# Seven value products through the output weights on TensorE, with a new order of the attention stages

## The chip, the cores and the metric

The program runs on one core of a Trainium2 chip. The metric is the device time of one execution in microseconds (us), lower is better. A core has TensorE (PE: matmuls and transposes; its weight loads are listed as PEld), VectorE (DVE), ScalarE (ACT), GpSimd (POOL) and SyncE (SP, which only issues transfers here). Each engine runs its own instruction list strictly in the order written, and engines wait for each other on semaphores.

## The reference

One pre-norm transformer block on x of shape (4, 1024, 128), so 4096 tokens: windowed attention, then a mixture of experts with two of eight experts per token.

```python
x = x + attn(layernorm(x));  x = x + ffn(layernorm(x))
# attn: 16 heads of 8, a window of 7 positions around each token
scores = einsum('bhld,bhlwd->bhlw', Q, Kw) / sqrt(8);  attn = softmax(scores)
fw = attn * conn;  fw = fw / (fw.sum(-1) + 1e-9)      # conn: a small network per head
out = einsum('bhlw,bhlwd->bhld', fw, Vw);  return out @ wo.T + bo
# ffn: softmax gate, top 2 of 8, h = silu(x@w1[e]) * (x@w3[e]), sum of weight * (h@w2[e])
```

## The kernel before, in words

The 4096 tokens are cut into eight chunks of 512 tokens (c = 0..7). Attention and the gate run over the chunks as a software pipeline; then a routing table is built, and the experts run over 71 slots of 128 tokens each. All data is 32-bit.

The stages of one chunk, in the order of its data: `ln1` (DVE statistics, POOL the inverse root, ACT the scaling), `turn` (PE transposes into `ps_tr`, ACT copies to `xnT`), `project` (three PE matmuls for K, Q, V into two banks `ps_proj`, ACT copies out), `qk` (elementwise query times shifted key for the seven window positions into `prod`: positions 0 to 3 by two DVE instructions, 4 to 6 by POOL), `score` (PE sums each head of `prod`, first the four DVE positions, then the three of POOL; ACT copies to `scoresT`), `turn_scores` (PE), `softmax_a` (DVE: maximum and subtraction), `exp` (ACT), `weigh` (POOL: times `conn`), `softmax_b` (DVE: sum, reciprocal, product), `turn_fw` (PE; ACT copies to `fwT`), `spread_pair` (PE spreads the head weights over channels for two positions at a time into `ps_pair`, which holds one pair), `pvs` (DVE: times the shifted values, into the four slots of `pv`), `out_unit` (PE: one slot times the output weights, four 128x128 matmuls summed into the bank `ps_att`), `residual` (DVE), `ln2` (DVE, POOL, ACT into `x2n`), `turn2` and `choose` (PE: gate logits), `gate` (DVE: top two), `gap_out` (ACT), `weights` (DVE), `weight_2` (POOL), and the store of the rows by SP.

Seven positions make four pairs, (0,1), (2,3), (4,5) and (6). Before the change POOL adds the two products of pair 0 and of pair 1 (`add`, L423 to L426), so that five units go through the output weights per chunk: two sums, and positions 4, 5, 6 singly (`UNITS`, L306).

`STEPS` (L291) sets the order. In step i every engine runs the same loop body, a hand-written list of `on(stage, i + lead, ...)`; `on` skips chunks outside 0 to 7. The lead says by how many chunks a stage runs ahead: in step i chunk i is in `spread_pair`, `pvs` and `out_unit`, chunk i+1 in the softmax, chunk i+2 in `qk` and `score`, chunk i+4 in `project`, chunk i-2 in the gate. Expert weights are loaded meanwhile into four buffers by SP, rounded by ACT (`w_hi_out`) and completed by POOL (`split_w`); SP's `load_w(n)` waits for split n-3, and the store of a chunk's rows stands behind two such loads in SP's list. From c = 2 on, ACT's `ln2` waits until the rows of chunk c-2 are stored, as they share a buffer.

## Time and profile before

| | |
|---|---|
| three runs | 492.60, 493.73, 496.71 us, median 493.73 |
| profiled execution | 492.6 us, span 490.6 us |
| granted TensorE clock, mean | 0.856 |
| busy | PE 394.5 us (80%), DVE 262.0 (53%), ACT 207.6 (42%), POOL 283.3 (58%) |
| chain that ended last | PE 66%, DVE 18%, DMA 5%, issue 5%, POOL 3%, ACT 2% |

The span has four stretches: the pipeline's filling up to 46.0 us, where the first `spread_pair` starts; the eight steps 0 to 7, to 216.3 us; the gate of the last chunks and the routing table, to 254.7 us, where the first gather of the experts starts; then the experts and the store. The change touches the first three. Read the waits of PE within 46 to 217 us first, then PE's order of work there with the idle time in brackets, then the granted clock of the same stretch (1.00 is 2.4 GHz, 0.50 is 1.2 GHz, and it takes these two levels only).

### The profile page before, as it was taken

Reading aid. Unit: us, or ns where it says so; the run is one execution under the profiler, and the core shown is the slowest. Engines: PE = TensorE matmul, PEld = TensorE weight load, DVE = VectorE, ACT = ScalarE, POOL = GpSimd, SP = SyncE. Lnnn points to the kernel's source line nnn. Section 1 sums busy time; section 2 is a strip of 40 time slices with the busy share of each in tenths; the row PEclk is TensorE's granted clock in tenths of the full one; section 3 lists DMA queues with packets and bytes.
Section 4 is the critical chain, followed back from the end, with each engine's and each line's share of the span. In section 5 each row is a group of like instructions: output and inputs, shape, how many; then the busy total and the mean of one; then the engine's idle time right before and its main releaser. Section 6 shows DMA issues by size and latency. Waiting matters only on the chain.

```text
span 490.6 us, 7822 instructions
## 1 busy us (share of the span) xinstructions
PE 394.5 (80%) x2210; PEld 289.7 (59%) x2210; DVE 262.0 (53%) x770; ACT 207.6 (42%) x440; POOL 283.3 (58%) x321
## 2 busy tenths in 40 slices
PE   6567897897959597872339999999999999999900
PEld 2222453553725264652227888888888888788800
DVE  4465737658282837454974454545445444444335
ACT  3655243524131313123843555555555555555500
POOL 3439849667463735520863766666676766667410
PEclk9898778997595878695557999999999999999965
DMA  5472010020201001001001111111111111111169
GB/s 165 121 210 91 8 43 1 0 66 1 64 1 39 27 25 41 23 22 44 1 7 28 50 45 50 48 46 51 44 48 48 48 50 44 45 44 50 33 205 319
DMA packets 26966, 28.15 MB, mean 57 GB/s; under 512 B 3680, under 2 KB 21472, under 8 KB 26928
## 3 DMA queue, kind: packets, MB, share of 16 engines
q1 hardware_dynamic: 21536, 17.48, 12.2%
q0 software_dynamic: 4544, 9.39, 7.1%
q10 hardware_dynamic: 848, 0.80, 0.6%
q8 instruction: 21, 0.34, 0.3%
q14 instruction: 17, 0.14, 0.1%
HBM read 18.71 MB, written 8.95 MB: 56 GB/s over the span
## 4 chain that ended last, share of the span: by engine, by line
PE 66%; DVE 18%; DMA 5%; issue 5%; POOL 3%; ACT 2%; SPq 1%; ACTq 0%; DVEq 0%; POOLq 0%
PE ps_att L1130 12%; PE ps_att L1040 9%; PE ps_pair L1025 7%; PE ps_fw L1121 6%; PE ps_score L979 4%; DVE attn_mem L726 4%; PE ps_proj L1112 3%; PE ps_pair L1112 3%; PE ps_proj L1114 3%; PE ps_pair L1113 3%; PE ps_proj L1113 3%; PE ps_pair L1114 3%; DVE attn_mem L873 2%; DVE values L795 2%; PE ps_fw L1013 2%
## 5 line engine op out<-in xcount | busy, mean ns | idle before, releaser
L480 POOL DMA_INDIRECT parts<-values,slot_meta x71 | 70.2, 988 | 51.2 <-ACT values L639 50.3
L473 POOL DMA_INDIRECT xn_mem<-token_rows,slot_meta x71 | 69.5, 978 | 27.3 <-issue 21.0
L924 DVE TENSOR_TENSOR soft_b<-soft_a,ps_pair 128x512 f32<-128x512 f32 x71 | 48.8, 688 | 54.1 <-ACT soft_a L626 48.4
L1130 PE MATMUL ps_att<-w_sb,hidT 128*128 x568 | 75.2, 275 | 0.6 <-ACT values L639 0.5
L795 DVE TENSOR_TENSOR values<-ps_pair,attn_mem 128x1024 f32<-128x1024 f32 (+1 forms) x32 | 34.8, 1088 | 69.7 <-PE ps_pair L1025 65.6
L1130 PEld LDWEIGHTS ps_att<-w_sb,hidT 128*128 128x128 f32 x568 | 69.0, 192 | 0.9 <-issue 0.9
L626 ACT ACTIVATE soft_a<-ps_proj 128x512 f32<-128x512 f32 x71 | 42.5, 598 | 45.0 <-PE ps_proj L1114 45.0
L632 ACT COPY hidT<-ps_fw 128x512 f32<-128x512 f32 x71 | 41.6, 586 | 38.4 <-PE ps_fw L1121 38.2
L1040 PEld LDWEIGHTS ps_att<-wo_sb,values 128*128 128x128 f32 x320 | 48.8, 239 | 13.7 <-issue 7.1
L1040 PE MATMUL ps_att<-wo_sb,values 128*128 128x128 f32 x320 | 53.1, 331 | 0.0
L1025 PE MATMUL ps_pair<-fwT,spread 32*128 32x512 f32 x112 | 44.0, 752 | 5.3 <-DVE values L795 5.3
L904 DVE CAST x_hi<-ps_tr 128x128 fp32r<-128x128 f32 x71 | 20.7, 292 | 50.4 <-PE ps_tr L1097 50.4
L1121 PE MATMUL ps_fw<-ident,soft_b 128*128 128x128 f32 x284 | 42.5, 272 | 0.0
L1121 PEld LDWEIGHTS ps_fw<-ident,soft_b 128*128 128x128 f32 x284 | 35.4, 140 | 9.7
L979 PE MATMUL ps_score<-attn_mem,heads 128*32 128x512 f32 x112 | 22.9, 795 | 20.5 <-DVE attn_mem L726 20.5
L426 POOL TENSOR_TENSOR values<-values 128x512 f32<-128x512 f32 x16 | 27.2, 1701 | 17.4 <-DVE values L795 17.4
L639 ACT ACTIVATE values<-ps_att,coef 128x128 f32<-128x128 f32 x71 | 26.1, 368 | 23.1 <-PE ps_att L1130 23.1
L1112 PE MATMUL ps_proj<-w_hi,x_hi 128*128 x71 | 34.7, 488 | 0.0
L967 PE MATMUL ps_proj<-xnT,wqkv 128*128 128x512 f32 x48 | 25.3, 646 | 7.3 <-ACT attn_mem L543 5.3
L420 POOL TENSOR_TENSOR attn_mem<-attn_mem 128x512 f32<-128x512 f32 x24 | 28.7, 1210 | 3.2 <-PE ps_score L979 1.8
L1112 PE MATMUL ps_pair<-w_hi,x_hi 128*128 x71 | 28.7, 404 | 0.0
L1113 PE MATMUL ps_pair<-w_lo,x_hi 128*128 x71 | 28.5, 402 | 0.0
(142 smaller groups left out, 676.4 us busy)
## 6 DMA issues: line engine op xcount, KB each, us to landing
w_raw_mem<-in_w SPq DMA_DIRECT2D x16, 256.0 KB, 3.6
attn_mem<-parts SPq DMA_DIRECT2D x8, 512.0 KB, 7.4
token_rows<-x2n SPq DMA_DIRECT2D x8, 260.0 KB, 3.6
x_tok<-in_x SPq DMA_DIRECT2D x8, 256.0 KB, 3.5
out_y<-x_tok SPq DMA_DIRECT2D x8, 256.0 KB, 5.3
xn_mem<-token_rows,slot_meta POOLq DMA_INDIRECT x71, 2.6
parts<-values,slot_meta POOLq DMA_INDIRECT x71, 2.3
w_raw_mem<-in_conn ACTq DMA_DIRECT2D x1, 504.9 KB, 4.1
```

Source lines behind the costliest of these rows:

```text
L473: nc.gpsimd.indirect_dma_start(out=xg[r], out_offset=None, in_=token_rows[:, :], in_offset=bass.IndirectOffsetOnAxis(ap=slot_meta[:, s, 0: ...
L480: nc.gpsimd.indirect_dma_start(out=parts[:, :], out_offset=bass.IndirectOffsetOnAxis(ap=slot_meta[:, s, 2:3].bitcast(U32), axis=0), in_=y[ ...
L626: nc.scalar.activation(sil[:, r % 2, :], ps_gate[r % 2][:], ACT.Silu).then_inc(silu_done, 1)
L795: nc.vector.tensor_tensor(pv[:, slot:slot + len(js), :], ps_pair[:, 0:len(js), :], windows(valsT, c, js), ALU.mult).then_inc(pv_ready, 1)
L924: nc.vector.tensor_tensor(hid[:, r % 2, :], sil[:, r % 2, :], ps_up[r % 2], ALU.mult).then_inc(hid_ready, 1)
L979: last = nc.tensor.matmul(ps_score[at * 2 * H:(at + 1) * 2 * H, :], heads[:, odd:odd + 2 * H], prod[:, j, :], start=(odd == 0), stop=(odd ...
L1025: last = nc.tensor.matmul(ps_pair[:, k, :], spread[rows, odd, :], fwT[rows, :], start=True, stop=True, tile_position=(at * 2 * H, 0))
L1040: last = nc.tensor.matmul(ps_att[:, t * D:(t + 1) * D], pv[:, UNITS[u], t * P:(t + 1) * P], wo_sb[:], start=(u == 0 and t == 0), stop=(u = ...
L1112: nc.tensor.matmul(dst[r % 2], x_hi[:, r % 2, :], hi, start=True, stop=False)
L1113: nc.tensor.matmul(dst[r % 2], x_hi[:, r % 2, :], lo, start=False, stop=False)
L1121: last = nc.tensor.transpose(ps_hid[:, j * P:(j + 1) * P], hid[:, r % 2, j * P:(j + 1) * P], ident[:])
L1130: last = nc.tensor.matmul(ps_y[:, 0:D], hidT[:, r % 2, j * P:(j + 1) * P], w2_sb[:, bass.ds(e, 1), j, :].rearrange("p a d -> p (a d)"), st ...
```

## The change

Seven units go through the output weights, one for each slot as `pvs` writes it, so `add` and its semaphore are gone from POOL, and a unit waits for its own pair alone. The four slots of `pv` come free by units: pair 0 of a chunk needs units 4 and 5 of the chunk before, pair 1 needs unit 6 of it, pair 2 needs units 0 and 1, pair 3 units 2 and 3. Units 5 and 6 of a chunk run at the start of the next step. The one loop body becomes three lists per engine, for steps -9 to -1, 0 to 5, and 6 to 11. DVE's and POOL's `qk` lead by three chunks where they led by two (PE's `score` still leads by two), POOL's `add_bias` by four where it led by one.

```diff
-        STEPS = range(-6, NC + 2)
+        FILL = range(-9, 0)
+        STEADY = range(6)
+        DRAIN = range(6, NC + 4)
-        UNITS = [0, 2, 0, 1, 2]
+        UNITS = [0, 1, 2, 3, 0, 1, 2]
```

On POOL the sums go, and a step of the middle list reads so:

```diff
-            def add(c, n):
-
-                pool.wait_ge(pv_ready, len(PAIRS) * c + n + 1)
-                nc.gpsimd.tensor_tensor(pv[:, 2 * n, :], pv[:, 2 * n, :], pv[:, 2 * n + 1, :], ALU.add).then_inc(sums_ready, 1)
-
...
+            for i in STEADY:
+                on(weight_2, i - 2)
+                on(qk, i + 3, 4)
+                on(ln1, i + 6)
+                on(qk, i + 3, 5)
+                on(weigh, i + 2)
+                on(split_w, i - 1, 1)
+                on(ln2, i)
+                on(qk, i + 3, 6)
+                on(add_bias, i + 4)
+                on(split_w, i, 0)
```

On ACT, parts of the first list and all of the middle one:

```diff
+            for i in FILL:
+                on(ln2, i - 1)
...
+                on(ln1, i + 5)
...
+                on(exp, i + 1)
...
+                on(qkv_out, i + 4)
+                on(x2nT_out, i - 2)
+                on(fwT_out, i + 1)
+                on(xnT_out, i + 5)
+                on(scoresT_out, i + 2)
...
+            for i in STEADY:
+                on(qkv_out, i + 4)
+                on(w_hi_out, i - 1)
+                on(exp, i + 1)
+                on(x2nT_out, i - 2)
+                on(ln1, i + 5)
+                on(ln2, i - 1)
+                on(fwT_out, i + 1)
+                on(scoresT_out, i + 2)
+                on(xnT_out, i + 5)
+                on(gap_out, i - 2)
```

On DVE, the unit that `pvs` waits for, and the middle list:

```diff
-                    at = len(UNITS) * c + [-1, 0, 1, 2][pair]
+                    at = len(UNITS) * c + [-1, 0, 2, 4][pair]
...
+            for i in STEADY:
                 on(pvs, i, 0)
                 on(residual, i - 1)
+                on(softmax_a, i + 1)
+                on(pvs, i, 1)
                 on(ln2, i - 1)
...
+                on(softmax_b, i + 1)
+                on(ln1, i + 7)
+                on(pvs, i, 2)
+                on(gate, i - 2)
+                on(pvs, i, 3)
+                on(qk, i + 3, 0)
+                on(qk, i + 3, 1)
+                on(choices, i - 2)
+                on(weights, i - 2)
```

On PE, the wait of a unit:

```diff
-                if u < 2:
-                    pe.wait_ge(sums_ready, 2 * c + u + 1)
-                elif u < 4:
-                    pe.wait_ge(pv_ready, len(PAIRS) * c + 3)
-                else:
-                    pe.wait_ge(pv_ready, len(PAIRS) * (c + 1))
+                pe.wait_ge(pv_ready, len(PAIRS) * c + u // 2 + 1)
```

Within the diff the lists of the other steps hold the same stages in other orders. Three places show the new order as it is built; the names are those of the stages above, and L1040 in the kernel before is L1100 in the changed one.

On PE, one step in the middle of the loop, from `spread_pair` of pair 1 on. Before (L979 is `score`, L1025 `spread_pair`, L999 `turn2`, L1013 `choose`, L1007 `turn_fw`, L957 `turn`, L1040 `out_unit`):

```order
L1025 MATMUL ps_pair<-fwT,spread 128x512 x2
L999 MATMUL ps_fw<-ident,x2n 128x128 x4
L1040 MATMUL ps_att<-wo_sb,values 128x128 x4
L979 MATMUL ps_score<-attn_mem,heads 32x512 x4
L1025 MATMUL ps_pair<-fwT,spread 128x512 x2
L1013 MATMUL ps_fw<-gw_sb,x2nT 128x8 x4
L1040 MATMUL ps_att<-wo_sb,values 128x128 x4
L1007 MATMUL ps_fw<-ident,soft_b 112x128 x4
L1025 MATMUL ps_pair<-fwT,spread 128x512
L957 MATMUL ps_tr<-ident,xn_mem 128x128 x4
L979 MATMUL ps_score<-attn_mem,heads 32x512 x3
L1040 MATMUL ps_att<-wo_sb,values 128x128 x12
```

The same stretch in the changed kernel (L1044 `score`, L1090 `spread_pair`, L1078 `choose`, L1022 `turn`, L1072 `turn_fw`, L1100 `out_unit`):

```order
L1090 MATMUL ps_pair<-fwT,spread 128x512 x2
L1100 MATMUL ps_att<-wo_sb,values 128x128 x8
L1090 MATMUL ps_pair<-fwT,spread 128x512 x2
L1078 MATMUL ps_fw<-gw_sb,x2nT 128x8 x4
L1100 MATMUL ps_att<-wo_sb,values 128x128 x4
L1044 MATMUL ps_score<-attn_mem,heads 32x512 x4
L1100 MATMUL ps_att<-wo_sb,values 128x128 x4
L1022 MATMUL ps_tr<-ident,xn_mem 128x128 x4
L1072 MATMUL ps_fw<-ident,soft_b 112x128 x4
L1044 MATMUL ps_score<-attn_mem,heads 32x512 x3
L1090 MATMUL ps_pair<-fwT,spread 128x512
L1100 MATMUL ps_att<-wo_sb,values 128x128 x8
```

The units moved apart: no run of three stands behind the second score, `turn_fw` stands behind the first score, and the last row here holds unit 4 and, of the next step, unit 5.

On DVE, the same step. Before (L726 is `qk`, L737 and L740 `softmax_a`, L795 `pvs`, L746 to L750 `softmax_b`), from `ln2` on:

```order
L706 BN_STATS stats<-x_tok 128x6 x4
L709 BN_AGGR moments<-stats 128x2 x4
L726 TENSOR_TENSOR attn_mem<-attn_mem 128x1024
L737 TENSOR_REDUCE top_score<-ps_tr 128x64
L740 TENSOR_TENSOR soft_a<-ps_tr,top_score 128x448
L795 TENSOR_TENSOR values<-ps_pair,attn_mem 128x1024
L726 TENSOR_TENSOR attn_mem<-attn_mem 128x1024
L746 TENSOR_REDUCE denom<-soft_b 128x64
L747 RECIPROCAL ps_tr<-denom 128x64
L750 TENSOR_TENSOR soft_b<-soft_a,ps_tr 128x448
L795 TENSOR_TENSOR values<-ps_pair,attn_mem 128x1024
```

In the changed kernel (L772 and L775 `softmax_a`, L781 to L785 `softmax_b`, L761 `qk`, L830 `pvs`):

```order
L772 TENSOR_REDUCE top_score<-ps_tr 128x64
L775 TENSOR_TENSOR soft_a<-ps_tr,top_score 128x448
L830 TENSOR_TENSOR values<-ps_pair,attn_mem 128x1024
L741 BN_STATS stats<-x_tok 128x6 x4
L744 BN_AGGR moments<-stats 128x2 x4
L781 TENSOR_REDUCE denom<-soft_b 128x64
L782 RECIPROCAL ps_tr<-denom 128x64
L785 TENSOR_TENSOR soft_b<-soft_a,ps_tr 128x448
L830 TENSOR_TENSOR values<-ps_pair,attn_mem 128x1024
L792 TENSOR_TENSOR logit<-ps_fw,gb_sb 128x32
L798 MAX best<-logit 128x8 x4
L802 MAX_INDEX best_at<-best,logit 128x8 x4
```

Both `qk` products left the softmax's stretch and now stand behind the step's last `pvs`, for the score of the next step.

On POOL, one step without `ln1`. Before, from the first `add` on (L426 `add`, L380 to L387 `ln2`, L395 `weigh`, L420 `qk`, L431 `weight_2`, L406 `add_bias`, L436 `split_w`):

```order
L426 TENSOR_TENSOR values<-values 128x512
L380 TENSOR_SCALAR moments<-moments 128x4
L381 TENSOR_SCALAR moments<-moments 128x4
L384 TENSOR_TENSOR moments<-moments,neg_half 128x4
L387 TENSOR_TENSOR moments<-moments 128x4
L395 TENSOR_TENSOR soft_b<-soft_a,conn 128x448
L426 TENSOR_TENSOR values<-values 128x512
L420 TENSOR_TENSOR attn_mem<-attn_mem 128x512 x2
L431 TENSOR_TENSOR x2n<-gap_exp,x2n 128x4
L406 TENSOR_TENSOR x_tok<-x_tok,bo_sb 128x512
L436 TENSOR_TENSOR w_lo<-w_raw_mem,w_hi 128x512 x2
L420 TENSOR_TENSOR attn_mem<-attn_mem 128x512
```

In the changed kernel (L427 `weight_2`, L421 `qk`, L396 `weigh`, L432 `split_w`, L381 to L388 `ln2`, L407 `add_bias`):

```order
L427 TENSOR_TENSOR x2n<-gap_exp,x2n 128x4
L421 TENSOR_TENSOR attn_mem<-attn_mem 128x512 x2
L396 TENSOR_TENSOR soft_b<-soft_a,conn 128x448
L432 TENSOR_TENSOR w_lo<-w_raw_mem,w_hi 128x512
L381 TENSOR_SCALAR moments<-moments 128x4
L382 TENSOR_SCALAR moments<-moments 128x4
L385 TENSOR_TENSOR moments<-moments,neg_half 128x4
L388 TENSOR_TENSOR moments<-moments 128x4
L421 TENSOR_TENSOR attn_mem<-attn_mem 128x512
L407 TENSOR_TENSOR x_tok<-x_tok,bo_sb 128x512
L432 TENSOR_TENSOR w_lo<-w_raw_mem,w_hi 128x512
```

`weigh` now stands behind `weight_2` and two `qk` products, and the two splits of a chunk's weights stand in two different steps.

## Rows read from the trace of the kernel before

**Rows 1.** The page: busy time, share of the span and count per engine.

```profile
PE 394.5 (80%) x2210; PEld 289.7 (59%) x2210; DVE 262.0 (53%) x770; ACT 207.6 (42%) x440; POOL 283.3 (58%) x321
```

**Rows 2.** Waits of PE, 46 to 217 us: total us, times, longest us.

```profile
PE ps_score L979 <- DVE attn_mem L726: 19.3, 6, 4.5
PE ps_pair L1025 <- DVE values L795: 5.3, 5, 1.6
```

**Rows 3.** Timeline, PE, 88 to 110 us: start us, us, what [idle before <-releaser].

```profile
88.80 1.13 PE L1025 MATMUL ps_pair<-fwT,spread 32*128 32x512 f32 x4
89.86 3.00 PE L967 MATMUL ps_proj<-xnT,wqkv 128*128 128x512 f32 x6
...
98.37 1.07 PE L979 MATMUL ps_score<-attn_mem,heads 128*32 128x512 f32 x8 [2.59 <-DVE attn_mem L726]
...
103.90 0.66 PE L957 MATMUL ps_tr<-ident,xn_mem 128*128 128x128 f32 x4
...
105.47 2.94 PE L1040 MATMUL ps_att<-wo_sb,values 128*128 128x128 f32 x24
108.35 1.13 PE L1025 MATMUL ps_pair<-fwT,spread 32*128 32x512 f32 x4
```

**Rows 4.** Windows, PE, all of the eight steps: us, busy, granted clock, DMA, GB/s.

```profile
83.20:117.40 34.20, 29.54 (x165) 1.00 0.09 24
117.40:134.30 16.90, 16.37 (x59) 0.50 0.19 47
...
sum 170.30, PE 145.17; mean PE 9.68
```

**Rows 5.** Windows, PE: the sum over the seven stretches at half clock alone.

```profile
sum 67.10, PE 64.68; mean PE 9.24
```

**Rows 6.** Timeline, PE, 115 to 135 us, at half clock.

```profile
117.93 1.93 PE L979 MATMUL ps_score<-attn_mem,heads 128*32 128x512 f32 x8 [2.59 <-DVE attn_mem L726]
...
123.53 2.06 PE L1040 MATMUL ps_att<-wo_sb,values 128*128 128x128 f32 x8
...
130.22 4.99 PE L1040 MATMUL ps_att<-wo_sb,values 128*128 128x128 f32 x24
```

**Rows 7.** Groups by line up to 265 us: busy us, mean ns | idle before <-releasers.

```profile
L1040 PE MATMUL ps_att<-wo_sb,values 128*128 128x128 f32 x320 | 53.1, 331 | 0.0
...
L426 POOL TENSOR_TENSOR values<-values 128x512 f32<-128x512 f32 x16 | 27.2, 1701 | 17.4 <-DVE values L795 17.4
```

**Rows 8.** Timeline, DVE and POOL in the softmax, 94 to 101 us.

```profile
94.80 0.62 DVE L740 TENSOR_TENSOR soft_a<-ps_tr,top_score 128x448 f32<-128x448 f32 x1
...
95.34 1.21 DVE L795 TENSOR_TENSOR values<-ps_pair,attn_mem 128x1024 f32<-128x1024 f32 x1
...
96.11 1.13 POOL L395 TENSOR_TENSOR soft_b<-soft_a,conn 128x448 f32<-128x448 f32 x1 [0.19 <-ACT soft_a L555]
96.47 1.85 DVE L726 TENSOR_TENSOR attn_mem<-attn_mem 128x1024 f32<-128x1024 f32 x1
97.19 2.27 POOL L426 TENSOR_TENSOR values<-values 128x512 f32<-128x512 f32 x1
...
99.82 0.62 DVE L750 TENSOR_TENSOR soft_b<-soft_a,ps_tr 128x448 f32<-128x448 f32 x1
```

**Rows 9.** Timeline, the filling, 30 to 41 us.

```profile
30.32 1.06 PE L979 MATMUL ps_score<-attn_mem,heads 128*32 128x512 f32 x6
...
33.38 0.56 ACT L549 COPY hidT<-ps_score 112x512 f32<-112x512 f32 x1
...
36.67 1.37 POOL L395 TENSOR_TENSOR soft_b<-soft_a,conn 128x448 f32<-128x448 f32 x1 [3.83 <-ACT soft_a L555]
...
40.24 0.89 DVE L746 TENSOR_REDUCE denom<-soft_b 128x64 f32<-128x448 f32 x1
```

**Rows 10.** Timeline, POOL, the gate's second weight, 104 to 106 us.

```profile
104.92 0.21 POOL L431 TENSOR_TENSOR x2n<-gap_exp,x2n 128x4 f32<-128x4 f32 x1 [3.17 <-DVE x2n L785]
```

**Rows 11.** The page's DMA issues: KB each, median us to landing.

```profile
token_rows<-x2n SPq DMA_DIRECT2D x8, 260.0 KB, 3.6
```

More of the change, by code:

```diff
@@ L828, in _ @@
                 on(weights, i - 2)
[L829 to L839 removed]
+                on(ln1, i + 7)
             dve.wait_ge(counted, 1)
@@ L1052, in _ @@
                 if i == -4:
                     connect()
+                on(spread_pair, i, 1)
+                on(spread_pair, i, 0)
+                on(out_unit, i, 1)
+                on(out_unit, i, 3)
+                on(out_unit, i - 1, 5)
+                on(score, i + 2, range(FIRSTS))
+                on(spread_pair, i, 2)
+                on(turn_fw, i + 1)
+                on(turn, i + 5)
+                on(turn2, i - 2)
+                on(score, i + 2, range(FIRSTS, WIN))
                 if i == -3:
@@ L1055, in _ @@
                     turn_conn()
+                on(choose, i - 2)
+            for i in STEADY:
+                on(out_unit, i - 1, 5)
+                on(spread_pair, i, 0)
+                on(out_unit, i - 1, 6)
+                on(turn2, i - 2)
+                on(project, i + 4)
+                on(turn_scores, i + 1)
                 on(spread_pair, i, 1)
-                on(turn2, i - 2)
                 on(out_unit, i, 0)
-                on(score, i + 2, range(FIRSTS))
+                on(out_unit, i, 1)
@@ L1060, in _ @@
                 on(spread_pair, i, 2)
                 on(choose, i - 2)
+                on(out_unit, i, 2)
+                on(score, i + 2, range(FIRSTS))
+                on(out_unit, i, 3)
+                on(turn, i + 5)
+                on(turn_fw, i + 1)
+                on(score, i + 2, range(FIRSTS, WIN))
+                on(spread_pair, i, 3)
+                on(out_unit, i, 4)
+            for i in DRAIN:
+                on(out_unit, i - 1, 5)
+                on(spread_pair, i, 0)
+                on(out_unit, i - 1, 6)
+                on(score, i + 2, range(FIRSTS))
+                on(turn2, i - 2)
+                on(turn_scores, i + 1)
+                on(spread_pair, i, 1)
+                on(project, i + 4)
+                on(turn, i + 5)
+                on(out_unit, i, 0)
@@ L1062, in _ @@
                 on(out_unit, i, 1)
-                on(turn_fw, i + 1)
-                on(spread_pair, i, 3)
-                on(turn, i + 5)
-                on(score, i + 2, range(FIRSTS, WIN))
+                on(spread_pair, i, 2)
+                on(choose, i - 2)
                 on(out_unit, i, 2)
                 on(out_unit, i, 3)
+                on(spread_pair, i, 3)
                 on(out_unit, i, 4)
+                on(turn_fw, i + 1)
+                on(score, i + 2, range(FIRSTS, WIN))
```

133 lines of the change are left out of this document (79 added, 54 removed).

## The prediction

> **What bounds the kernel now.** I read the page's busy times first, then the waits of PE in the attention loop, then PE's timeline there, then the granted clock of the same stretch. PE is the busiest engine, POOL the second [rows 1]. In the loop (46.0 to 216.3 us, eight steps, 170.3 us) PE is busy for 145.17 us [rows 4], so it idles 25.1. Of this 19.3 us stand before the first half of `score`, released each time by DVE's `qk`, and 5.3 before `spread_pair`, released by `pvs` [rows 2]. One step shows why: the `qk` of pair 1 starts on DVE at 96.47, behind the softmax and a `pvs`, takes 1.85 us beside POOL's sum, and PE's score starts as it ends, after 2.59 us of idling [rows 3, 8]. The idle time is only half of the loss. After the same 2.59 us one step later the granted clock is 0.50 (1.2 GHz), and it stays so for 16.9 us [rows 4, 6]. Seven such stretches add up to 67.1 us with 64.68 us of PE's busy time [rows 5]. That the clock is the cost can be read from one instruction group: eight matmul rows of a unit take 2.06 us at half clock [rows 6], three units in a run at full clock 108.35 - 105.47 = 2.88 us, so 0.96 each [rows 3]. At full clock the loop's work would be 145.17 - 64.68 / 2 = 112.8 us. The 170.3 us are therefore 112.8 of work, 32.3 lost to the clock and 25.1 of idle time. Neither POOL nor DVE is full in it; what they do late is what costs.
>
> **The change part by part.**
>
> *POOL's sums go.* Sixteen sums, 27.2 us busy [rows 7]. POOL waited 17.4 us for DVE ahead of them, and PE did not wait for them in the loop [rows 2], so this alone gives nothing; what it gives is the `qk` of 1.85 us no longer beside a sum of 2.27 us [rows 8], which is not PE's wait any more anyway. Zero.
>
> *PE gets two more units a chunk.* 16 units by 0.96 us are 15.4 us at full clock. The bounds are the unit at half clock, 2.06 us, so 33.0; the mean before, 53.1 us / 40 units = 1.33 [rows 7], would give 21.2. I take 15.4 and charge the half clock separately, below. The work becomes 112.8 + 15.4 = 128.2 us.
>
> *`qk` moves one step ahead.* Score of chunk i+2 now needs products that DVE wrote at the end of the step before, so the 19.3 us go. What is late next? I followed one full step by the new lists, from unit 5 of the chunk before at 0, with PE's durations at full clock. PE needs 16.96 us (19.55 from spread to spread, less 2.59 [rows 3]) plus 2 x 0.96, so 18.9. `spread_pair` of pair 0 ends at 2.1, its `pvs` at 3.4, `turn_scores` at 6.9. Then comes DVE's chain: `softmax_a` from 7.0 to 8.3, `pvs` 1.2 more to 9.5, `ln2` to 10.8. Beside it ACT's exponential and POOL's `weigh` are done 2.4 us after the subtraction's start (94.80 to 97.24 [rows 8]), and 10.2 at the latest if ACT's weight rounding stands ahead, so `softmax_b`, which ends at 100.44 with a product of 0.62 [rows 8] and takes about 2.2 in all, runs to 13.0, `ln1` to 14.2, `pvs` of pair 2 to 15.4, and the gate's first read to 15.6. PE reaches `turn_fw`, which needs that read and `softmax_b`, at 15.4: it waits 0.2 to 0.5 us. All other waits of PE have over half a microsecond of slack. In steps 4 and 5 neither `project` (3.00) nor `turn` (0.66) is left [rows 3], PE needs about 15.5, and the same walk gives 0.5 to 1.5 us of waiting; steps 6 and 7 about 1 each. Eight steps together: 6 us of idle time where there were 25.1. This is the sum's softest term. It is bounded below by 2 (the wait for the gate's read alone) and above by 12 (twice the walk).
>
> *The clock.* The half clock follows idle time, as ahead of the score at 117.93 [rows 6]. With idle pieces of at most about 1.5 us, spread over the steps, I keep two stretches of mean length (67.1 / 7 = 9.6 [rows 5]), some 20 us, which lose 10; an estimate between the ends. Bounds: none, and 35 us, which lose 17.5. The Trainium skill ("TensorE: Matmul & The Clock Gate", Part 1) says of the clock that "the default state is throttled, and activity releases the throttle". By it a PE that never idles would lose nothing here, and the loop would be 134 us. The trace does not go that far: from 117.93 to 130.22 us PE worked without a gap and stayed at 0.50 [rows 4, 6]. So I keep the 10.
>
> The loop is then 128.2 + 6 + 10 = 144.2 us, against 170.3: **-26.1**.
>
> *The filling.* ACT copies the first scores out at 33.38 although PE ended them at 31.38, since a layer norm stood ahead; and DVE starts `softmax_b` at 40.24 although `weigh` ended at 38.04, since two `qk` and a layer norm stood ahead [rows 9]. The new lists put both copies of data first: up to 2.0 + 2.2 = 4.2 us. POOL now runs `weigh` ahead of the next three products, so the following score comes later; I take 3.0, bounds 0 and 4.2. The earlier part of the filling issues the same PE work in the same order; ACT's first small activation now waits for `conn` ahead of the first layer norm, but ACT waited for the second layer norm anyway, so nothing.
>
> *The end.* From the last unit to the routing table the chain (residual, statistics, layer norm, gate, weight) has the same instructions: zero, and if a list order costs there, it is about 1 us. Units 5 and 6 of the last chunk are in the 15.4.
>
> *Moves that I cost at nothing.* `add_bias` three chunks earlier on POOL waits for the small loads in the filling, with POOL's next layer norm queued behind it; ACT wants that one about a microsecond later still. SP's list is unchanged, but its loads wait for splits that now come a step later (first of the rivals). The experts after 254.7 us are the same instructions.
>
> **Sum.** 492.6 (the profiled execution) - 26.1 - 3.0 = 463.5. That execution stands 1.1 us below the median of the three, so I predict **464**.
>
> **The rivals.**
>
> 1. *The store becomes the wait* (471 to 484, chance 0.12). `split_w` of the second half now stands behind `weigh`, SP's load waits for it, the store of a chunk's rows stands behind the load, and ACT's `ln2` two chunks later waits for the store's 3.6 us [rows 11]; `fwT_out` and with it the next `spread_pair` stand behind `ln2` on ACT. In the walk the store lands just in time at 18.9 us a step and about 1 us late at 15.5. If the load ahead delays the landing by 2 us, steps 3 to 6 idle 2 to 3 us each. Idle 12 and half clock 35: 128.2 + 12 + 17.5 = 157.7, so 480 less up to 9.
>
> 2. *All goes as the lists mean* (448 to 457, chance 0.15). Idle 2, no half clock, filling 4.2: 492.6 - 40.1 - 4.2 = 448. For it speaks the stretch from 83.2 to 117.4 us, all at full clock despite a 2.59 us wait in it [rows 3, 4]; against it the 16.9 us that follow.
>
> 3. *The clock stays as it was* (about 490, chance 0.09). If the same share of PE's busy time falls at half clock (64.68 / 145.17 = 0.446), the busy time is 128.2 / (1 - 0.223) = 165.0, plus 6: the loop is 171 us, and only the filling is won. For it: some work at half clock did not bring the clock back before; against: the share followed the idle time.
>
> 4. *A new ring of waits, and slower* (509, chance 0.06). POOL's `weigh` stands behind `weight_2`, which waits for DVE's `weights`, which waits for `gap_out`, ACT's last work of a step; queued behind `weight_2` are two `qk` products, a layer norm and `weigh`, and for `weigh` wait `softmax_b`, `turn_fw` and the next spread. POOL already idled 3.17 us for this `weights` [rows 10], where nothing urgent stood behind it. In the walk `weigh` has 1.6 us of slack at DVE. If the ring is longer than PE's step by the 25.1 us that PE idled before (3.1 a step), the clock falls as before, and 165.0 + 25.1 = 190.1: +19.8 - 3.0. It is slower than before from about 1.8 us of idling a step on. The Trainium skill ("Perfetto Trace Analysis", Identifying the Most-Contended Engine) advises to relieve the engine with the highest occupancy first, and this change loads it further; by that rule alone the time would rise by the 21.2 us above, to 514. The same section warns that matmul busy time is a poor measure for TensorE, and the trace bears that out: 32.3 us of PE's busy time are the clock's. So this stays the least likely.
>
> **How the numbers follow.** The forecast (457 to 471) gets 0.58, the rivals 0.12, 0.15, 0.09 and 0.06. The range 449 to 482 takes the forecast whole and nearly all of rivals 1 and 2, some 0.83. A difference of 1% (4.9 us) is about what a measurement of this kernel can tell from none. Faster by more than that: 0.58 + 0.12 + 0.15 = 0.85; within it: 0.09; slower: 0.06.
>
> **What would show it.** In the changed profile: no wait of PE's score on `qk` in the loop; PE's idle time from the first spread to the last unit 2 to 12 us, its largest part before `turn_fw` or `spread_pair`; steps 2 and 3 at about 19 to 19.5 us, 4 and 5 at 15.5 to 17; half-clock stretches of 0 to 35 us in the loop; first spread at 42 to 44 us. It would be wrong if ACT's `ln2` is released by the store (rival 1), if POOL's `weigh` starts behind a late `weight_2` (rival 4), or if the half clock covers 50 us or more of an otherwise unbroken loop (rival 3).

## The result and the profile after

The changed kernel takes **445.9 us** (median of four runs, 444.9 to 446.3); the kernel before, run beside it, 494.9 us (492.6 to 496.7). The ratio is 0.901, with a 95% interval of 0.896 to 0.905; ratios here and below leave out slow runs, those more than 1.5% above the fastest of the same kernel. The prediction was 464 us with a range of 449 to 482: the direction and the place of the gain were right, its size was not. The time lies 3 us below the range.

The page of the changed kernel, busy time per engine and the granted clock of TensorE in 40 slices of the span (tenths of full speed):

```profile
PE 378.0 (85%) x2338; PEld 285.9 (64%) x2338; DVE 258.5 (58%) x770; ACT 206.7 (47%) x440; POOL 257.1 (58%) x305
...
PEclk9699999999999998555799999999999999999955
```

PE has 128 matmul rows more than in [rows 1] (16 units of eight rows) and is busy for 16.5 us less. Counted from 1, slices 4 to 15 and the first third of slice 16 hold the attention loop. Slices 4 to 15 are at 9, and the 8 of slice 16 comes from what follows the loop: the busy time that went is half clock.

The loop of the changed kernel in windows, all engines: us, then busy time and count of each engine, granted clock, DMA share, GB/s. Shown are steps 2 and 4 and the sum of the eight steps.

```profile
74.19:92.96 18.77, 18.77 (x116) 11.65 (x115) 12.52 (x34) 8.86 (x20) 9.89 (x12) 1.00 0.10 29
...
111.29:126.88 15.59, 15.59 (x106) 10.21 (x105) 12.59 (x36) 5.84 (x16) 10.02 (x12) 1.00 0.15 52
...
sum 130.07, PE 129.38 PEld 83.02 DVE 91.95 ACT 52.93 POOL 73.25; mean PE 16.17 PEld 10.38 DVE 11.49 ACT 6.62 POOL 9.16
```

The row that answers to the sum in [rows 4] is the last: eight steps in 130.07 us, 129.38 of them busy, where there were 170.3 and 145.17. Steps 0 to 6 are now as long as PE's own work in them, to the hundredth; only step 7 has idle time. The waits of PE in the loop are a single row (us in total, times, longest), in the place of the two in [rows 2]:

```profile
PE ps_fw L1064 <- ACT x2n L526: 0.7, 1, 0.7
```

The rest of the gain is in the filling. Timeline of PE of the kernel before, and then of the changed kernel, from `turn_fw` of chunk 0 to the first spread:

```profile
42.43 1.10 PE L1007 MATMUL ps_fw<-ident,soft_b 128*112 128x128 f32 x4 [2.19 <-DVE soft_b L750]
...
46.01 1.13 PE L1025 MATMUL ps_pair<-fwT,spread 32*128 32x512 f32 x4
```

```profile
38.20 0.65 PE L1072 MATMUL ps_fw<-ident,soft_b 128*112 128x128 f32 x4 [0.92 <-DVE soft_b L785]
...
40.26 1.13 PE L1090 MATMUL ps_pair<-fwT,spread 32*128 32x512 f32 x4
```

The first spread comes 5.75 us earlier. `turn_fw` starts 4.23 us earlier, which is the order. Between it and the spread 1.52 us more are won, because the matmuls of that stretch run at full clock: its first four take 0.65 us and not 1.10. Before, the granted clock was 0.50 from 42.4 to 45.8 us.

Against the prediction's sum, from the profiled executions (492.6 before, 446.1 after): idle time 0.7 instead of 6 (-5.3), half clock none instead of 20 us (-10), filling -5.75 instead of -3.0 (-2.75), work 129.4 instead of 128.2 (+1.2). 463.5 less these 16.85 is 446.65, about 0.5 us above the measured 446.1.

### The profile page after: what moved, and what is told of

Its sections match the earlier page's. It is cut to its first block, busy times and chain, and to the rows that moved or that the text cites. A ratio compares the mean times of both kernels' runs of the same rounds, so it can differ in the third digit from the quotient of the medians.

```text
span 444.2 us, 8062 instructions
## 1 busy us (share of the span) xinstructions
PE 378.0 (85%) x2338; PEld 285.9 (64%) x2338; DVE 258.5 (58%) x770; ACT 206.7 (47%) x440; POOL 257.1 (58%) x305
## 3 DMA queue, kind: packets, MB, share of 16 engines
q1 hardware_dynamic: 21536, 17.48, 13.3%
## 4 chain that ended last, share of the span: by engine, by line
PE 44%; POOL 22%; issue 11%; DVE 10%; DMA 7%; ACT 3%; SPq 1%; ACTq 0%; POOLq 0%; DVEq 0%
PE ps_att L1100 11%; POOL parts L496 10%; POOL xn_mem L489 10%; PE ps_pair L1090 7%; PE ps_att L1229 4%; PE ps_proj L1032 4%; PE ps_score L1044 3%; DVE attn_mem L938 3%; DMA xn_mem<-token_rows,slot_meta 2%; PE ps_fw L1220 2%; DMA attn_mem<-parts 2%; PE ps_fw L1078 2%; PE ps_proj L1211 1%; PE ps_pair L1211 1%; PE ps_pair L1212 1%
## 5 line engine op out<-in xcount | busy, mean ns | idle before, releaser
L1100 PEld LDWEIGHTS ps_att<-wo_sb,values 128*128 128x128 f32 x448 | 52.9, 191 | 24.0 <-issue 20.6
L1100 PE MATMUL ps_att<-wo_sb,values 128*128 128x128 f32 x448 | 59.9, 283 | 0.0
L830 DVE TENSOR_TENSOR values<-ps_pair,attn_mem 128x1024 f32<-128x1024 f32 (+1 forms) x32 | 34.7, 1085 | 22.5 <-PE ps_pair L1090 22.2
L1090 PE MATMUL ps_pair<-fwT,spread 32*128 32x512 f32 x112 | 36.0, 640 | 0.0
L421 POOL TENSOR_TENSOR attn_mem<-attn_mem 128x512 f32<-128x512 f32 x24 | 28.6, 1206 | 4.0 <-PE ps_score L1044 2.6
L1032 PE MATMUL ps_proj<-xnT,wqkv 128*128 128x512 f32 x48 | 26.4, 676 | 5.1 <-ACT attn_mem L559 3.1
L1213 PE MATMUL ps_pair<-w_hi,x_lo 128*128 x71 | 28.3, 399 | 0.0
L1212 PE MATMUL ps_proj<-w_lo,x_hi 128*128 x71 | 28.3, 398 | 0.0
```

The costliest lines, as they stand in the source:

```text
L1032: nc.tensor.matmul(ps_proj[n % 2][:], wqkv[:, j, :], xnT[:], start=True, stop=True).then_inc(projected, 1)
L1090: last = nc.tensor.matmul(ps_pair[:, k, :], spread[rows, odd, :], fwT[rows, :], start=True, stop=True, tile_position=(at * 2 * H, 0))
L1100: last = nc.tensor.matmul(ps_att[:, t * D:(t + 1) * D], pv[:, UNITS[u], t * P:(t + 1) * P], wo_sb[:], start=(u == 0 and t == 0), stop=(u = ...
L1212: nc.tensor.matmul(dst[r % 2], x_hi[:, r % 2, :], lo, start=False, stop=False)
```

## The experiments

The theories. **A**, the prediction's: PE's idle time and the half clock behind it are the cost, and each microsecond of waiting costs about as much again in clock. **B**: the sums on POOL were the brake. **C**: the half clock belongs to a sort of work, whatever PE's waits. **D**, formed after the first runs: the half clock depends on the length of the single wait or on its place in the step.

This table is worked out from the profiled execution of each kernel. The loop runs from the first spread to the end of the last unit (0.2 us later than the prediction's end); idle is the loop less PE's busy time; half clock is the time at 1.2 GHz, added up from windows of a microsecond; work is the loop less idle time and less half of the busy time at half clock. In six runs the profiled execution is the longest of the four: old order with seven units (480.9 us), filler (474.9), qk ahead only (463.7), new order with five units (451.8), three passes (475.6) and two passes at pair 1 (471.9). Their rows show the mechanism, and the median the size.

| kernel | median us (lowest to highest) | first spread | loop | idle | half clock | work |
|---|---|---|---|---|---|---|
| before | 494.9 (492.6-496.7) | 46.0 | 170.5 | 25.1 | 68.3 | 112.5 |
| changed | 445.9 (444.9-446.3) | 40.3 | 130.1 | 0.7 | 0 | 129.4 |
| old order, seven units | 478.1 (475.3-480.9) | 44.4 | 161.3 | 17.1 | 34.4 | 127.8 |
| filler | 466.4 (461.2-474.9) | 43.9 | 156.3 | 15.5 | 30.7 | 125.6 |
| qk ahead only | 461.4 (459.7-463.7) | 44.4 | 143.4 | 12.4 | 34.1 | 114.8 |
| qk ahead, seven units | 457.2 (455.7-459.8) | 44.2 | 135.3 | 3.8 | 6.8 | 128.1 |
| new order, qk late | 463.7 (461.7-466.6) | 51.9 | 136.1 | 4.2 | 3.4 | 130.2 |
| new order, five units | 450.1 (446.1-451.8) | 40.3 | 136.2 | 11.3 | 20.5 | 115.4 |
| two passes at pair 2 | 453.2 (451.9-455.2) | 39.3 | 137.1 | 6.9 | 0 | 130.2 |
| three passes at pair 2 | 470.8 (467.8-475.6) | 39.1 | 160.4 | 13.1 | 37.5 | 129.1 |
| two passes at pair 1 | 468.0 (464.3-471.9) | 39.8 | 156.8 | 11.2 | 34.1 | 128.7 |
| new order, six units | 441.1 (440.2-442.9) | 38.9 | 126.8 | 4.0 | 0 | 122.8 |
| six units, choose early | 438.6 (437.8-443.8) | 38.9 | 124.2 | 2.0 | 0 | 122.2 |
| five units, mended | 461.2 (460.6-461.6) | 40.2 | 146.7 | 19.8 | 27.3 | 114.2 |

### Seven units alone, in the old order

```diff
-        UNITS = [0, 2, 0, 1, 2]
+        UNITS = [0, 1, 2, 3, 0, 1, 2]
...
-                on(add, i, 0)
...
-                on(add, i, 1)
...
                 on(out_unit, i, 0)
+                on(out_unit, i, 1)
                 on(score, i + 2, range(FIRSTS))
...
+                on(out_unit, i, 2)
+                on(out_unit, i, 3)
                 on(turn_fw, i + 1)
```

> The kernel before with seven products and no POOL sums, all engines in the old order. Idle time and clock decide (theory A): 16 more units of 0.96 us on PE, the stalls ahead of score stay because DVE's qk still stands a step late, and the clock falls behind them as before: 494.9 + 15 to 21 = 510 to 516 us; down to 500 if the later steps hide a part. The sums on POOL were the brake (theory B): the qk on DVE no longer runs beside a sum, the stalls shrink by half or more, 446 to 470 us.

Measured: 478.1 us, ratio 0.967 (0.960 to 0.974), so faster than before in spite of 15 us more work, and between the two theories. PE's largest wait in the loop, and the stall that answers to the 2.59 us of [rows 3]; then, on DVE, the `qk` that ends it, and POOL beside it:

```profile
PE ps_score L971 <- DVE attn_mem L718: 12.4, 6, 3.6
```

```profile
92.35 1.06 PE L971 MATMUL ps_score<-attn_mem,heads 128*32 128x512 f32 x8 [1.70 <-DVE attn_mem L718]
```

```profile
90.44 1.86 DVE L718 TENSOR_TENSOR attn_mem<-attn_mem 128x1024 f32<-128x1024 f32 x1
```

```profile
91.18 3.32 POOL L419 TENSOR_TENSOR attn_mem<-attn_mem 128x512 f32<-128x512 f32 x2
```

The `qk` is as slow as beside a sum (1.86 us against 1.85 in [rows 8]), and POOL's own two `qk` products now run where the sum ran. With POOL on small work only, the same instruction took 1.20 us (at 93.03 in the kernel before). So B's gain is not there: taking the sums away did not free this `qk`. The stall is shorter by 0.89 us, and so are four of the five others, by 0.88 or 0.89 (2.13 became 1.25, 3.00 became 2.11, 2.59 became 1.71, the last 4.51 became 3.62): one unit more now stands ahead of the score, 0.96 us by the prediction's price, and its work fills the wait. Theory A had charged all 16 units in full; those that fall into idle time cost nothing, and the shorter waits halve the time at half clock.

### Filling the stall with idle work

The three matmuls write into the bank that the score then overwrites.

```diff
-                    pe.wait_ge(qk_ready, 2 * (c + 1))
                     if c:
                         pe.wait_ge(scoresT_ready, c)
+                    if c >= 2:
+                        for n in range(3):
+                            nc.tensor.matmul(ps_score[:, 0:3 * P], ident[:], wqkv[:].rearrange("p a n -> p (a n)"), start=True, stop=True,
+                                             skip_group_check=True)
+                    pe.wait_ge(qk_ready, 2 * (c + 1))
```

> The kernel before, with three matmuls that write nothing of use (each 128x384, about 0.73 us at full clock) ahead of the wait for qk in each score from chunk 2 on: 13 us more work for PE, in time in which it idles. A (the clock follows PE's idle time): the stalls still last as long, but hold work, so the half clock behind them goes in whole or part: of 32 us lost, 15 to 30 come back, 465 to 480 us. C (the half clock belongs to the sort of work, as some of it ran without a gap and stayed slow): nothing comes back, 492 to 500 us.

Measured: 466.4 us, ratio 0.942 (0.933 to 0.951). One filler and the score behind it:

```profile
88.84 2.10 PE L976 MATMUL ps_score<-wqkv,ident 128*128 128x384 f32 x6
91.60 1.06 PE L983 MATMUL ps_score<-attn_mem,heads 128*32 128x512 f32 x8 [0.66 <-DVE attn_mem L726]
```

Nothing became ready earlier; the 2.76 us before the score only hold 2.1 us of useless work. The kernel is 28 us faster, and the time at half clock fell from 68.3 to 30.7 us in the longest of the runs. C falls: the same work runs at full clock when PE does not stand before it.

### Moving qk alone

```diff
-                if i >= 0:
-                    on(qk, i + 2, 0)
...
-                on(qk, i + 2, 1)
+                if i < 0:
+                    on(qk, i + 2, 1)
...
                 on(pvs, i, 3)
+                if i >= -1:
+                    on(qk, i + 3, 0)
+                    on(qk, i + 3, 1)
```

> The kernel before, with only DVE's two qk products moved from the step of their score to the end of the step before; sums, units and all else stay. A: the 19.3 us ahead of score go, and most of the 32 us of half clock behind them: 441 to 462 us, near or below the changed kernel, which has 15 us more PE work. B (the sums on POOL are the brake): 480 to 495 us. If the order of the other stages is needed too: between, 462 to 480 us, with a new wait of PE named in the trace.

Measured: 461.4 us, ratio 0.934 (0.928 to 0.940): A, near the upper end. The stall ahead of `score` is gone, and these are the waits of PE in the loop now:

```profile
PE ps_pair L1027 <- DVE values L795: 6.7, 8, 1.6
PE ps_fw L1009 <- DVE logit L757: 3.4, 4, 1.1
PE ps_att L1042 <- POOL values L426: 2.0, 3, 1.5
```

Two thirds of the change's gain come from these two products. What is left are waits of the old order, and one of them is for a sum on POOL. No wait is longer than 1.6 us now, and still 34.1 us of the loop are at half clock.

### qk ahead and seven units, the rest in the old order

The edits of the first and the third experiment together, in their main lines:

```diff
+        UNITS = [0, 1, 2, 3, 0, 1, 2]
...
-                on(add, i, 0)
-                on(add, i, 1)
...
+                if i >= -1:
+                    on(qk, i + 3, 0)
+                    on(qk, i + 3, 1)
```

> The kernel before with the two simple parts of the change alone, seven units without POOL sums and DVE's qk at the end of the step before; every other stage stays in the old order. Work of PE 127.8 us as in the changed kernel. If the rest of the rewriting is worth only the filling (4 us): 448 to 452 us. If the old order keeps waits of its own (spread behind pvs, turn_fw behind the gate's read, 12 us with five units, less here because two more units stand between): idle time 4 to 9 us, as much again from the clock, 456 to 466 us.

Measured: 457.2 us, ratio 0.934 (0.928 to 0.941). The ratio is that of the run before, as the kernel before, run beside each, took 491.3 us here and 494.3 there; so the 4 us between the two medians are not shown by the ratios. In the profiled loops the two units more a chunk cost 13.3 us of work against the run before and give back 8.6 of idle time and 12.8 of clock (loop less idle time and work is 16.2 us there and 3.4 here). One of the four waits that are left, with the four small transposes ahead of it, and what follows; then the same place one step later:

```profile
116.73 0.60 PE L983 MATMUL ps_tr<-ident,hidT 112*128 112x112 f32 x4
118.13 1.13 PE L1019 MATMUL ps_pair<-fwT,spread 32*128 32x512 f32 x4 [0.80 <-DVE values L787]
119.18 1.12 PE L993 MATMUL ps_fw<-ident,x2n 128*128 128x128 f32 x4
...
135.89 1.13 PE L1019 MATMUL ps_pair<-fwT,spread 32*128 32x512 f32 x4 [0.79 <-DVE values L787]
136.95 0.66 PE L993 MATMUL ps_fw<-ident,x2n 128*128 128x128 f32 x4
```

The four transposes of L993 take 1.12 us behind the wait of 0.80 us, and 0.66, at full clock, behind the one of 0.79. A third such wait, 0.80 us at 152.35, was again followed by half clock. In the changed kernel a unit stands between the first and the second spread, and two between the second and the third, so that `pvs` is done when PE asks. That, with the filling (44.2 to 40.3), is what the rest of the rewriting is worth: 11 us by the medians, 9.5 between the profiled executions.

### The new order with the POOL sums

```diff
-        UNITS = [0, 1, 2, 3, 0, 1, 2]
+        UNITS = [0, 2, 0, 1, 2]
...
+                on(add, i + 1, 0)
                 on(ln1, i + 6)
                 on(qk, i + 3, 5)
                 on(weigh, i + 2)
+                on(add, i + 1, 1)
```

> The changed kernel's orders, with the five units and the sums on POOL as before. A: the order is what won, so nearly all of the gain stays; PE has 15.4 us less to do, so 430 to 450 us, with some idle time coming back because DVE's and ACT's chains do not get shorter with PE's work (at most 446 unless that idle time brings the half clock back). B: the sums are the brake, 480 to 495 us.

Measured: 450.1 us, ratio 0.910 (0.902 to 0.917): nearly all of the gain without the change's first half, as A has it. But it is 4 us slower than the changed kernel, though PE has 14 us less to do. The two ratios' intervals overlap, so the 4 us are at the edge of what these runs can tell; that the 14 us bring nothing is clear. The waits of PE in the loop:

```profile
PE ps_score L1056 <- POOL attn_mem L422: 4.8, 5, 1.4
PE ps_pair L1102 <- DVE values L842: 3.0, 8, 0.5
PE ps_att L1117 <- POOL values L428: 2.1, 1, 2.1
```

The sums push POOL's last `qk` product behind the score that needs it, and shorter work on PE leaves `pvs` uncovered. In the profiled executions these waits, with 20 us at half clock, cost more than the units.

### The new order with qk late

```diff
-                on(qk, i + 3, 1)
+                on(qk, i + 2, 1)
...
                 on(residual, i - 1)
+                on(qk, i + 2, 0)
                 on(softmax_a, i + 1)
                 on(pvs, i, 1)
+                on(qk, i + 2, 1)
...
-                on(qk, i + 3, 0)
-                on(qk, i + 3, 1)
```

> The changed kernel with DVE's two qk products alone put back to the step of their score (one behind residual, one behind the pvs of pair 1); units, POOL and all other orders stay. A (the stall ahead of score is what cost): PE waits again for qk, 1.5 to 2.5 us in each of six steps, and the clock falls behind some of these waits: 445.9 + 10 to 16 of idle time + 5 to 16 of clock = 460 to 478 us. If the rest of the new order carries the gain: 446 to 452 us.

Measured: 463.7 us, ratio 0.946 (0.939 to 0.954). The time is in A's interval for another reason than A gave. In the loop PE never waits for `qk`: in the new order the first half of `score` stands behind `choose` and a unit, late enough for a `qk` of the same step. Two thirds of the loss are in the filling, whose list has the second `qk` near the end of a step (the first edit above):

```profile
46.57 1.94 PE L1044 MATMUL ps_score<-attn_mem,heads 128*32 128x512 f32 x8 [6.43 <-DVE attn_mem L761]
```

The first spread comes at 51.9 instead of 40.3. The loop is 6 us longer: 3.5 us more of waits, most of them for DVE's gate and `pvs`, which come later now, and 3.4 us at half clock. So the stall of the kernel before has two cures in this change, the earlier product and the later score, and either one is enough in the loop.

### The idle time that the prediction expected

The prediction's walk had a layer norm's statistics on DVE between `softmax_b` and the `pvs` of pair 2 in each step. The changed kernel, DVE in step 2, and PE's `turn_fw`, which needs the gate's first read (L792):

```profile
85.06 0.62 DVE L785 TENSOR_TENSOR soft_b<-soft_a,ps_tr 128x448 f32<-128x448 f32 x1
85.60 1.22 DVE L830 TENSOR_TENSOR values<-ps_pair,attn_mem 128x1024 f32<-128x1024 f32 x1
86.73 0.18 DVE L792 TENSOR_TENSOR logit<-ps_fw,gb_sb 128x32 f32<-128x32 f32 x1
```

```profile
88.41 0.60 PE L1072 MATMUL ps_fw<-ident,soft_b 128*112 128x128 f32 x4
```

The `pvs` follows the softmax at once. The list has `ln1` of chunk i + 7 there, and there are eight chunks, so after step 0 that entry is empty. PE has 1.50 us of slack at `turn_fw` (1.06 in step 4), not a wait of 0.2 to 0.5. The next run puts two such passes in, one more than the walk had, to make the idle time that was predicted.

```diff
+            def more():
+                for n in range(2):
+                    for t in range(NT):
+                        last = nc.vector.bn_stats(extra_stats[:, t, :], ident[:])
+                    link(last)
+                    for t in range(NT):
+                        last = nc.vector.bn_aggr(extra_moments[:, t, :], extra_stats[:, t, :])
+                    link(last)
...
                 on(softmax_b, i + 1)
                 on(ln1, i + 7)
+                if i >= 1:
+                    more()
                 on(pvs, i, 2)
```

> The changed kernel, with two more passes of layer-norm statistics on DVE (of no use, 1.25 us each) between softmax_b and the pvs of pair 2 in steps 1 to 5, the place where the prediction's walk had one such pass that the program does not have there. PE's turn_fw has 1.1 to 1.5 us of slack there now, so it should wait about 1.0 to 1.4 us in each of the five steps, 5 to 7 us together, which is the idle time that was predicted for the change. A (idle time in small pieces brings the half clock too, about as much as itself): 455 to 465 us. If pieces of about a microsecond do not lower the clock: 450 to 453 us. If the slack is larger than thought: 446 to 448 us.

Measured: 453.2 us, ratio 0.925 (0.918 to 0.932). Two of the four waits ahead of `turn_fw`, and the loop as one window of PE:

```profile
109.26 0.62 PE L1086 MATMUL ps_fw<-ident,soft_b 128*112 128x128 f32 x4 [1.55 <-DVE logit L792]
...
126.60 0.62 PE L1086 MATMUL ps_fw<-ident,soft_b 128*112 128x128 f32 x4 [1.57 <-DVE logit L792]
```

```profile
39.28:176.33 137.05, 130.19 (x813) 1.00 0.14 39
```

Idle time 6.9 us, about the 6 of the prediction, and the time is 7.3 us above the changed kernel's: mostly the idle time itself and no clock. So the clock's 10 us were a second error, apart from the first. The two passes take 2.63 us together (105.16 to 107.79 on DVE). The four waits at `turn_fw`, 1.14 to 1.57 us, would be at most 0.26 us each with a single pass: by this estimate the one pass that the walk counted would make under 1 us of waiting there, and not 6.

### Longer waits, and the same pass elsewhere

Three passes in the same place:

```diff
-                for n in range(2):
+                for n in range(3):
```

> As the run with two more passes of statistics on DVE ahead of the pvs of pair 2 (PE idle 1.1 to 1.6 us ahead of turn_fw, 6.9 us in all, no half clock), now with three: PE waits 2.4 to 2.8 us in each of steps 2 to 5, about 13 us in all, as long as the stalls of the kernel before (2.1 to 4.5 us), but in another place of the step. If the length of a single wait decides over the clock: half-clock stretches behind two or more of the waits, 463 to 475 us. If the place decides (theory D: waits between the small instructions, spread_pair, turn and choose, lower it, and waits among the matmuls of score and the units do not): no half clock, 458 to 461 us.

Measured: 470.8 us, ratio 0.950 (0.942 to 0.958). PE at one of the waits:

```profile
138.06 0.82 PE L1086 MATMUL ps_fw<-ident,soft_b 128*112 128x128 f32 x4 [2.88 <-DVE logit L792]
138.81 1.93 PE L1058 MATMUL ps_score<-attn_mem,heads 128*32 128x512 f32 x6
```

The half score that takes 1.06 us in [rows 9] takes 1.93 behind it. And two passes at the `pvs` of pair 1:

```diff
                 on(softmax_a, i + 1)
+                if i >= 1:
+                    more()
                 on(pvs, i, 1)
```

> The changed kernel with the same two more passes of statistics on DVE in steps 1 to 5, but between softmax_a and the pvs of pair 1, so that spread_pair of pair 2 waits and choose follows it: 0.5 us of slack there, so about 2.0 us of idle time a step, 10 us together. D (the place decides): the clock falls behind some of these waits, 459 to 470 us. If the length decides and 2 us is too short: 454 to 457 us without any half clock.

Measured: 468.0 us, ratio 0.944 (0.936 to 0.952). The waits of PE in the loop, and one of them:

```profile
PE ps_pair L1104 <- DVE values L842: 10.5, 5, 2.1
```

```profile
114.18 1.19 PE L1104 MATMUL ps_pair<-fwT,spread 32*128 32x512 f32 x4 [2.11 <-DVE values L842]
115.30 1.88 PE L1092 MATMUL ps_fw<-gw_sb,x2nT 128*128 128x8 f32 x8
```

All five waits of 2.11 us are followed by 6.8 us at half clock each, and behind waits of 2.44 and 2.88 us the clock falls in the place where it held at 1.14 to 1.57. Length decides in this comparison, since the place is the same with two and with three passes, and D's place alone does not. But length is not all: with qk ahead only, no wait was longer than 1.6 us and 34.1 us were at half clock; the clock also fell behind two of the three 0.8 us waits named above, and held behind the 2.59 us at 98.37 of [rows 3]. What else about the work around a wait counts stays open.

### Six units

```diff
+        UNITS = [0, 2, 3, 0, 1, 2]
...
+                on(add, i + 1, 0)
                 on(ln1, i + 6)
```

> The changed kernel's orders with six units: pair 0 alone is summed on POOL, one unit (0.96 us) less a chunk on PE. The chain of the other engines leaves PE's slack as the limit (theory A with the walk of the prediction): 7.7 us less work, idle time 2 to 5 us and as much again lost to the clock, so 440 to 449 us: about the same as the changed kernel. If PE's work were the only bound: 438 us. If each sum on POOL costs what the run with five units showed (6 us for two, though PE had 15 less to do): 448 to 451 us.

Measured: 441.1 us, ratio 0.901 (0.895 to 0.907), against 445.9 for the changed kernel at the same ratio: the kernel before took 491.3 us beside this run, so the 5 us are not shown by the ratios. In the profiled executions the loop is 3.3 us shorter: PE works 6.6 us less and idles 3.3 us more, with no half clock. The waits, in total:

```profile
PE ps_pair L1099 <- DVE values L839: 2.7, 8, 0.4
PE ps_fw L1073 <- ACT x2n L535: 1.3, 1, 1.3
```

In the loop a unit of work less is worth having as long as only waits of this size come in its place. The first row can be filled (against the six-unit kernel):

```diff
                 on(out_unit, i, 0)
-                on(spread_pair, i, 2)
                 on(choose, i - 2)
+                on(spread_pair, i, 2)
...
-                on(exp, i + 1)
                 on(x2nT_out, i - 2)
+                on(exp, i + 1)
```

> The six-unit kernel with choose ahead of the spread of pair 2 on PE and ACT's x2nT_out ahead of exp: the 0.36 us that PE waits there in six steps for the pvs of pair 1 is filled by choose. 2 us less idle time: 438 to 440 us (441.1 before this). If x2nT comes late instead, the wait only moves: 441 to 444 us.

Measured: **438.6 us**, ratio 0.890 (0.882 to 0.899), the fastest kernel here; each of its runs (437.8 to 443.8) is below every run of the changed kernel. The waits of the first row:

```profile
PE ps_pair L1099 <- DVE values L839: 1.0, 3, 0.4
```

### Five units with the waits mended: a miss

The same reordering of `choose` with five units, and on POOL:

```diff
                 on(add, i + 1, 1)
-                on(split_w, i - 1, 1)
-                on(ln2, i)
                 on(qk, i + 3, 6)
+                on(ln2, i)
+                on(split_w, i - 1, 1)
```

> The changed order with five units and both sums on POOL, with the waits that its first version showed mended: choose ahead of the spread of pair 2, POOL's last qk product ahead of ln2 and a weight split, and choose ahead of the sum's unit in the last steps. PE's work is 115 us as in the first version. If few small waits are left and the clock stays up: a loop of 118 to 121 us, 434 to 438 us, below the six units. If POOL's two sums still make weigh or the products late: idle 5 us and more with half clock behind it, 440 to 449 us.

Measured: 461.2 us, ratio 0.933 (0.926 to 0.939), 11 us worse than the version that it should mend. ACT's largest wait in the loop; one instance of it, with the split of the weights on POOL, SP's load and store behind it, and ACT; and PE's largest wait:

```profile
ACT x2n L538 <- DMA token_rows<-x2n: 33.7, 3, 11.3
```

```profile
105.20 1.29 POOL L438 TENSOR_TENSOR w_lo<-w_raw_mem,w_hi 128x512 fp32r<-128x512 f32 x1
106.51 0.33 SPq L342 DMA_DIRECT2D w_raw_mem<-in_w  x1
106.95 0.38 SPq L357 DMA_DIRECT2D token_rows<-x2n  x1
...
111.18 1.65 ACT L538 ACTIVATE x2n<-x_tok,moments 128x128 f32<-128x128 f32 x4 [11.33 <-DMA token_rows<-x2n]
112.73 0.67 ACT L589 ACTIVATE fwT<-ps_fw,conn_col 112x512 f32<-112x512 f32 x1
```

```profile
PE ps_pair L1102 <- ACT fwT L589: 11.3, 3, 4.1
```

This is the chain of the prediction's first rival: the later weight split makes SP's load late, the store stands behind the load, ACT's `ln2` waits for the store and `fwT_out` stands behind `ln2`. In the changed kernel the same chain is there and ends in time, but for 0.7 us. ACT's largest wait of that kernel in the loop:

```profile
ACT x2n L526 <- DMA token_rows<-x2n: 19.3, 4, 6.6
```

19.3 us of waiting on ACT, and none of it reaches PE but the 0.7 us shown at the start.

## Why the prediction was wrong

- **What bounds the kernel, and the cost of the clock**: right. The filler run shows it by itself, since useless work in the stall makes the kernel 28 us faster.
- **Work of PE, 128.2 us**: 129.4 measured, so the price of a unit at full clock held. The Trainium skill ("Perfetto Trace Analysis", Identifying the Most-Contended Engine) advises to optimize the engine of the highest occupancy first. Read as a warning against giving that engine more work, it would make this change slower; here the trace speaks against that reading, with 15 us more work and a time that falls by 49.
- **POOL's sums, zero**: right for the old order's `qk` (1.86 us without the sum, 1.85 beside it), since POOL's own products take the sum's place. Wrong as a whole: with `qk` ahead a unit waits for a sum, and in the new order the sums make POOL's product late. With five units in the new order the kernel is 4 us slower, at the edge of what the runs can tell.
- **Idle time, 6 us: the first step that failed.** The walk ran one step by the lists and counted DVE's `ln1` in it, an entry that is empty after step 0. In its place the trace has 1.1 to 1.5 us of slack at `turn_fw` and 0.7 us of idle time in the whole loop, below the lower bound of 2. Without that entry the walk itself would have had 0.7 to 1.0 us of slack in steps 2 and 3, and at most 0.3 us of waiting in steps 4 and 5. But it was too tight elsewhere too: step 2 has 1.50 us of slack and step 4 has 1.06, and it took two passes, not one, to make 6.9 us of idle time. Which other entries it had too long stays open.
- **Half clock, 20 us: the second.** I took the half clock to follow idle time, and kept two of the seven stretches for 6 us of it in short pieces. The changed kernel had none, and with the idle time made by two passes (four waits of 1.14 to 1.57 us) there was still none, while five waits of 2.11 us brought 34 us. Idle time does not give the half clock by its sum: in the old order with `qk` ahead 12.4 us in waits of at most 1.6 us came with 34.1 us. What does give it is open. The Trainium skill says that "activity releases the throttle" ("TensorE: Matmul & The Clock Gate", Part 1), and I set that aside for the stretch at half clock without a gap. By it the loop would have been 134 us; 130.1 were measured with PE idle for 0.7, so the trace of the changed kernel agrees with it.
- **Filling, -3.0**: measured -5.75. The order gave 4.23, the upper bound (4.2), in part by luck: the two waits that the prediction named shrank by 1.94 and 2.17 us, the first score also ended 0.73 us earlier, and `softmax_a` now waits 0.75 us more, behind DVE's `qk`. The 1.52 of the clock there was not in the sum.
- **End, zero**: right. From the last unit to the end of the span it is 273.9 us, 274.1 before.
- **The choice among the cases.** The second rival, all as the lists mean, said 448 to 457 and is the nearest to what happened, with less idle time and a larger filling; I gave it 0.15. Both errors pushed the same way, since the half clock was worked out from the idle time. Two sums are slightly off: 463.5 and the 1.1 us make 464.6, not 464, and the fourth rival is slower than before from 1.0 us of idling a step on by its own numbers ((170.3 + 3.0 - 165.0) / 8), not 1.8. Neither changes the account.
- **The ring (fourth rival)** had slack. POOL in steps 3 and 4:

```profile
100.75 1.14 POOL L396 TENSOR_TENSOR soft_b<-soft_a,conn 128x448 f32<-128x448 f32 x1 [4.00 <-ACT soft_a L571]
...
112.59 0.21 POOL L427 TENSOR_TENSOR x2n<-gap_exp,x2n 128x4 f32<-128x4 f32 x1 [4.05 <-DVE x2n L820]
...
116.33 1.14 POOL L396 TENSOR_TENSOR soft_b<-soft_a,conn 128x448 f32<-128x448 f32 x1 [1.27 <-ACT soft_a L571]
```

`weight_2` does wait for DVE, 4.05 us, but `weigh` behind it still waits 1.27 us for the exponential: the queue was done before its data came.

## What to carry to other kernels

Where PE runs at half clock behind its waits, look at each wait, not at their sum alone, and fill or shorten the long ones first: in the new order five waits of 2.1 us cost over twice their time, and several of 0.4 to 1.6 us only their own. A short wait is not safe for that: in the old order waits of at most 1.6 us came with 34.1 us at half clock, so read the granted clock behind each. Work that can be added to the busiest engine is free where it falls into its waits, so take off an engine only what leaves no new wait (the best kernel here has six units, not seven and not five). When walking a step through rewritten lists, check for every entry in which steps it has something to do.

## What was unexpected of the hardware

One wait of 2.11 us in a step of some 21 to 24 us was followed by 6.8 us at 1.2 GHz, five times of five, while in another run a wait of 1.55 us at another instruction of the step left 2.4 GHz granted throughout. In the old order a wait of 0.80 us ahead of a spread, with transposes before it, was followed by a fall twice, and the same wait a third time, 0.79 us, by none. On DVE one and the same `qk` took 1.20 us while POOL had small work, and 1.85 or 1.86 beside a sum or a product on POOL.
